# Last stage in sixteen chunks of 256 tokens, with bias products over 128 rows

### Which function is being tuned?

```python
# _L1_attn_ref, from the attended values on (res is the normalised, modulated x)
out = res + _lin(out, Wf, bf)
res2 = out
on = _ln(out, g2, b2)
ffn = _lin(jax.nn.relu(_lin(on, Wr1, br1)), Wr2, br2)
return res2 + ffn
# ...
x = x + ga * _L1_attn_ref(h, ...)
h = _layernorm(x, axis=-1) * (1 + cb) + sb
# _L1_ffn_ref: token mixing along the sequence, then
r = sigmoid(xr @ W_r.T)
k_act = square(relu(xk @ W_k.T))
out = r * (k_act @ W_v.T)
# ...
x = x + gb * out
```

### What was edited?

The last stage has its own `CHUNK = 256`, so it runs 16 chunks in 19 iterations. A chunk has two token tiles instead of four, so one pair (`PAIRS = 1`); operations over a chunk's tokens are 128x256 instead of 128x512, and the products into features (D, K) have 256 columns. The bias rows become a 128-row tile, zero outside its first two rows, and the ones a 128-row tile. Most of their preparation moves into the attention stage, on VectorE; what depends on the first bias through `Wr1` is left in iteration 0 of the last stage. VectorE's list loses the second `product` and the second `with_residual`. In the experts, the low part of `b2` gets 128 rows, the upper 64 of them zero.

```diff
 # experts
-                            pe.matmul(y_ps[d][:], b2[1][0:EXPERTS, d * P:(d + 1) * P], weight_t[0:EXPERTS, :],
-                                      start=False, stop=False)
+                            pe.matmul(y_ps[d][:], b2[1][:, d * P:(d + 1) * P], weight_t[:], start=False, stop=False)
...
 # attention, VectorE, in one step
                     if number == AHEAD_STEP + 1:
                         ahead.vector(vec)
+                        ahead.wait_small(vec)
+                        ahead.wait_identity(vec)
+                        tail.prepare(vec, bias_scratch[:], bias_high[:])
...
+def bias_split(vec, step, out, rows, high, low, ident, done):
+
+    vec.tensor_copy(high, rows).then_inc(step.semaphore, step.one())
+    step.wait()
+    vec.tensor_tensor(low, rows, high.bitcast(F32), ALU.subtract).then_inc(step.semaphore, step.one())
+    step.wait()
+    vec.tensor_scalar(low, low, ident[0:2, 1:2], None, ALU.mult).then_inc(step.semaphore, step.one())
+    step.wait()
+    vec.scalar_tensor_tensor(out, high.bitcast(F32), ident[0:2, 0:1], low, ALU.mult, ALU.add).then_inc(done, 1)
...
 # TailWeights
+        self.bias_rows, self.ones = sb("bias_rows", [P, 2 * DIM + hidden], F32R), sb("ones", [P, CHUNK], F32R)
+        self.b2 = pair("b2", [P, KT, 2])
+    def prepare(self, vec, scratch, high):
+
+        step = Steps(vec, self.bias_step)
+        vec.memset(scratch, 0.0).then_inc(self.bias_step, step.one())
+        step.wait()
+        vec.tensor_copy(self.bias_rows[:], scratch).then_inc(self.bias_step, step.one())
+        step.wait()
+        vec.memset(scratch[:, 0:CHUNK], 1.0).then_inc(self.bias_step, step.one())
+        step.wait()
+        vec.tensor_copy(self.ones[:], scratch[:, 0:CHUNK]).then_inc(self.bias_step, step.one())
...
+        bias_split(vec, step, self.bias_rows[0:2, place], self.bias[:, place], high, scratch[0:2, place], self.ident,
+                   self.bias_step)
 # stage_tail
+    CHUNK = 256
+    CT, CHUNKS = CHUNK // P, SEQ // CHUNK
...
-        bias, bias_rows, ones = w.bias, sb("bias_rows", [2, BIASES], F32R), sb("ones", [2, CHUNK], F32R)
+        bias, bias_rows, ones, b2 = w.bias, w.bias_rows, w.ones, w.b2
...
-                        pe.matmul(bank(kind, c, m)[:], bias_rows[:, place:place + P], ones[:], start=True, stop=False)
+                        pe.matmul(across(kind, c, m), bias_rows[:, place:place + P], ones[:, 0:CHUNK], start=True, stop=False)
...
-                pe.wait_ge(bias_step, 2)
-                for k in range(KT):
-                    mm = product3(pe, banks[BANKS - 1][0:2, :], cut(b2, slice(None), k), cut(w_r1, slice(None), k),
-                                  k == 0, k == KT - 1)
-                mm.then_inc(bias_full, 1)
+                def carry_bias():
+                    for k in range(KT):
+                        mm = product3(pe, banks[BANKS - 1][0:2, :], cut(b2, slice(None), k), cut(w_r1, slice(None), k),
+                                      k == 0, k == KT - 1)
+                    mm.then_inc(bias_full, 1)
...
                             turn("A", c0, k, attended[:, c0 * CT:(c0 + 1) * CT])
-                        if c0 == 0:
-                            pe.wait_ge(bias_ready, 1)
                     if c1 is not None:
                         pe.wait_ge(hat1_ready, CT * (c1 + 1))
+                        if c1 == 0:
+                            pe.wait_ge(bias_ready, 1)
...
                             to_tokens("B", c0, n, a_t, w_f, KT, F_BIAS)
+                        if c0 == 0:
+                            carry_bias()
...
+                    if c0 == 0:
+                        carried_bias()
...
-                    if c3 is not None:
-                        product(c3, 1)
...
-                    if c1 is not None:
-                        with_residual(c1, 1)
```

More of the change, by code:

```diff
@@ L1000, in first @@
                             spread_weights(0, q)
-                        sp.wait_ge(b2_step, 2)
+                        sp.wait_ge(b2_step, 3)
                         spread_weights(0, RING - 1)
@@ L1371, in first @@
                         own_step.wait()
-                        vec.tensor_tensor(b2[1][0:EXPERTS, :], b2_raw[0:EXPERTS], b2[0][0:EXPERTS, :].bitcast(F32),
+                        vec.tensor_tensor(b2[1][:], b2_raw, b2[0][:].bitcast(F32),
                                           ALU.subtract).then_inc(b2_step, own_step.one())
+                        own_step.wait()
+                        vec.tensor_scalar(b2[1][EXPERTS:P, :], b2[1][EXPERTS:P, :].bitcast(F32), 0.0, None,
+                                          ALU.mult).then_inc(b2_step, own_step.one())
                         own_step.wait()
@@ L1781, in stage_attention @@
         score_row, dots = sb("score_row", [P, HEAD_DIM]), sb("dots", [P, TILES, ROWS_V])
+        bias_scratch, bias_high = sb("bias_scratch", [P, 4 * DIM]), sb("bias_high", [2, 2 * DIM], F32R)
         max_ps = [room.ps(f"max{n}", [P, 512]) for n in range(HALVES)]
@@ L2145, in __init__ @@
         self.bias = sb("bias", [2, 2 * DIM + hidden])
+        self.bias_rows, self.ones = sb("bias_rows", [P, 2 * DIM + hidden], F32R), sb("ones", [P, CHUNK], F32R)
+        self.b2 = pair("b2", [P, KT, 2])
+        self.bias_step = self.room.sem("bias_step")
         self.mod_cols = sb("mod_cols", [P, MOD // P, BATCH])
@@ L2157, in loading @@
         return Loading(self.room, "load", self.loads, self.weights, staging, self.ident[:])
+    def prepare(self, vec, scratch, high):
[7 more added lines that the diff above has]
+        vec.tensor_copy(self.ones[:], scratch[:, 0:CHUNK]).then_inc(self.bias_step, step.one())
+        b2_now = self.cols[:, KT:2 * KT].unsqueeze(2).to_broadcast([P, KT, 2])
+        vec.tensor_copy(self.b2[0][:], b2_now).then_inc(self.bias_step, step.one())
+        step.wait()
+        vec.tensor_tensor(self.b2[1][:], b2_now, self.b2[0][:].bitcast(F32),
+                          ALU.subtract).then_inc(self.bias_step, step.one())
+        place = slice(0, 2 * DIM)
+        bias_split(vec, step, self.bias_rows[0:2, place], self.bias[:, place], high, scratch[0:2, place], self.ident,
+                   self.bias_step)
 def stage_tail(nc, attended, h_d, x_in, out_d, mod_d, w):
+    CHUNK = 256
+    CT, CHUNKS = CHUNK // P, SEQ // CHUNK
     HIDDEN = 2 * DIM
@@ L2193, in stage_tail @@
         f, k2 = room.pair("f", [P, HT, CHUNK]), room.pair("k2", [P, KT, CHUNK])
-        b2 = room.pair("b2", [P, KT, 2])
-        bias, bias_rows, ones = w.bias, sb("bias_rows", [2, BIASES], F32R), sb("ones", [2, CHUNK], F32R)
+        bias, bias_rows, ones, b2 = w.bias, w.bias_rows, w.ones, w.b2
         y = sb("y", [P, 2, 2, DIM])
@@ L2199, in stage_tail @@
         relu, square = sb("relu", [P, KT, CHUNK]), sb("square", [P, KT, CHUNK])
-        bias_hi, bias_low = (part[0:2, 0:2].rearrange("p a n -> p (a n)") for part in (f[0], mixed))
-        one = square[0:2, 0]
+        row_hi, row_low = (part[0:2, 0:HIDDEN // CHUNK].rearrange("p a n -> p (a n)") for part in (f[0], mixed))
         sig = sb("sig", [P, CT, DIM])
@@ L2213, in stage_tail @@
         a_hi_ready, a_ready = sem("a_hi_ready"), sem("a_ready")
-        r_ready, bias_step, bias_full, bias_ready = sem("r_ready"), sem("bias_step"), sem("bias_full"), sem("bias_ready")
+        r_ready, bias_full, bias_ready = sem("r_ready"), sem("bias_full"), sem("bias_ready")
         var_ready, root_ready = [sem(f"var_ready{n}") for n in range(2)], [sem(f"root_ready{n}") for n in range(2)]
@@ L2235, in by_tile, with across @@
             return bank(kind, c, n)[:].rearrange("p (t n) -> p t n", n=DIM)
+        def across(kind, c, n):
+            return bank(kind, c, n)[:, 0:CHUNK]
         def wait_full(engine, kind, c, n):
@@ L2367, in to_features @@
                         place = bias_at + m * P
-                        pe.matmul(bank(kind, c, m)[:], bias_rows[:, place:place + P], ones[:], start=True, stop=False)
+                        pe.matmul(across(kind, c, m), bias_rows[:, place:place + P], ones[:, 0:CHUNK], start=True, stop=False)
                     for k in range(KT):
-                        mm = product3(pe, bank(kind, c, m)[:], cut(weights, slice(None), k, slice(m * P, (m + 1) * P)),
+                        mm = product3(pe, across(kind, c, m), cut(weights, slice(None), k, slice(m * P, (m + 1) * P)),
                                       cut(moving, slice(None), k), k == 0 and bias_at is None, k == KT - 1)
@@ L2442, in a_high @@
                         wait_full(act, "A", c, k)
-                        act.activation(a_t[0][:, k], bank("A", c, k)[:], ACT.Copy).then_inc(a_hi_ready, 1)
+                        act.activation(a_t[0][:, k], across("A", c, k), ACT.Copy).then_inc(a_hi_ready, 1)
                 def normed(c):
@@ L2448, in normed @@
                         wait_full(act, "C", c, k)
-                        act.activation(b_t[0][:, k], bank("C", c, k)[:], ACT.Copy,
```

(24 more changed lines are left out.)

### What did one profiled run look like?

How to read it: one execution, slowest core, us unless ns; L and a number is a source line. 1 busy time by engine, 2 the same in 40 slices (tenths; PEclk the granted TensorE clock), 3 DMA queues, 4 the chain that set the end, 5 groups by cost and what they waited for, 6 DMA issues and landing times. The chain is left out here.

```text
span 3390.4 us, 54694 instructions
## 1 busy us (share of the span) xinstructions
PE 3131.4 (92%) x18342; PEld 2549.7 (75%) x18342; DVE 2250.4 (66%) x4898; ACT 1309.6 (39%) x1844; POOL 831.4 (25%) x823
## 2 busy tenths in 40 slices
PE   3998876999999999988699999999999999996997
PEld 2777764787787778766388888888888888885885
DVE  4776647687677768648666666666666666643775
ACT  1444424332232233225344444444444444441654
POOL 0111110000000000002034444444444444452344
PEclk7999987999999999987699999999999999997998
DMA  3000015233233323334400000000000000001110
GB/s 119 19 27 30 25 39 168 77 100 98 81 96 98 94 72 108 98 102 146 121 20 19 19 19 17 17 17 19 19 19 19 19 19 19 19 2 56 47 36 25
DMA packets 152219, 183.33 MB, mean 54 GB/s; under 512 B 33147, under 2 KB 95999, under 8 KB 152073
## 3 DMA queue, kind: packets, MB, share of 16 engines
q1 hardware_dynamic: 151352, 181.08, 17.3%
q10 hardware_dynamic: 720, 0.40, 0.1%
HBM read 148.46 MB, written 32.93 MB: 54 GB/s over the span
## 5 line engine op out<-in xcount | busy, mean ns | idle before, releaser
L1989 PEld LDWEIGHTS at_out<-at_values,at_prob 128*128 128x128 f32 x8192 | 999.4, 192 | 75.2 <-issue 2.8
L1989 PE MATMUL at_out<-at_values,at_prob 128*128 (+1 forms) x8192 | 1014.2, 276 | 0.0
L2056 DVE TENSOR_REDUCE at_half_max<-at_max 128x1 f32<-128x512 f32 x1024 | 658.8, 685 | 406.0 <-PE at_max L1954 400.3
L2031 ACT ACTIVATE at_prob<-at_score 128x1024 f32<-128x1024 f32 x512 | 524.3, 1024 | 725.7 <-PE at_score L1964 723.9
L1140 ACT ACTIVATE moe_hidden<-moe_hidden,moe_b 128x512 f32<-128x512 f32 x320 | 220.2, 690 | 653.5 <-PE moe_hidden L125 595.9
L1954 PE MATMUL at_max<-at_k_stack,at_q_stack 96*128 96x512 bf16 x1024 | 326.4, 388 | 29.0 <-DMA at_k_stack<-parts_dram 16.7
L1964 PE MATMUL at_score<-at_q_stack,at_k_stack 120*128 120x512 bf16 x1024 | 307.8, 381 | 0.4 <-ACT at_prob L2031 0.4
L1919 POOL TENSOR_TENSOR at_product<-at_mixed,at_weight 128x1024 f32<-128x1024 f32 x64 | 123.1, 1924 | 713.0 <-DVE at_weight L2112 713.0
L123 PE MATMUL moe_hidden<-moe_x_t_hi,moe_w_hi 128*128 128x512 f32 x640 | 256.4, 401 | 23.3 <-PEq L933 18.8
L123 PE MATMUL moe_y<-moe_scaled_hi,moe_w_hi 128*128 128x512 f32 x640 | 254.9, 398 | 0.0
L125 PE MATMUL moe_hidden<-moe_x_t_hi,moe_w_lo 128*128 128x512 f32 x640 | 254.0, 397 | 0.0
(11 more groups left out here) (384 smaller groups left out, 5090.7 us busy)
## 6 DMA issues: line engine op xcount, KB each, us to landing
moe_spread<-expert_weights_dram SPq DMA_DIRECT2D x512, 128.0 KB, 2.9
parts_dram<-pj_parts SPq DMA_DIRECT2D x16, 768.0 KB, 3.5
at_q_stack<-parts_dram SPq DMA_DIRECT2D x384, 32.0 KB, 1.7
at_k_stack<-parts_dram SPq DMA_DIRECT2D x384, 32.0 KB, 1.7
moe_x<-x_ga_dram SPq DMA_DIRECT2D x16, 512.0 KB, 4.3
moe_load_staging<-in_moe_w_dram SPq DMA_DIRECT2D x16, 512.0 KB, 4.8
ga_x_ln<-in_x_dram SPq DMA_DIRECT2D x4, 1024.0 KB, 5.9
ga_x_res<-in_x_dram SPq DMA_DIRECT2D x4, 1024.0 KB, 5.7
```

The lines of the kernel that those rows point to most:

```text
L1989: mm = pe.matmul(bank[:, place:place + V_USED], prob[head.half][:, j, t * P:(t + 1) * P], values[:, b * TILES + j, 0:V_USED], start=(j == ...
L2031: act.activation(prob[scoring.half][:, t], score_ps[t % 2][:], ACT.Exp).then_inc(prob_ready, 1)
L2056: vec.tensor_reduce(half_max[:, t, half:half + 1], max_ps[half][:], X_AXIS, ALU.max).then_inc(max_read, 1)
```

### What were the times without the change?

| what | us |
|---|---|
| median of 3 runs | 3395.03 (3394.73 to 3398.34) |
| the profiled execution's own time | 3392.39 |
| its span in the trace | 3390.4 |
| TensorE busy in the span | 3131.4 (92%) |
| VectorE busy in the span | 2250.4 (66%) |
| last stage: first matmul starts | 3072.18 |
| last stage: its fourth iteration, the first with all four groups, starts | 3152.89 |
| GpSimd, mean of `y*gate` and of `x+y` on two token tiles (128x512) | 1.42 and 1.29 |

### What was predicted before the run?

VectorE was to bound the last stage: 13 full iterations 217 us, filling and draining about 42 each, 301 in all, 17 less; experts 6 less, attention about 1 more: 22 less, 3372 us, 8 in 10 between 3342 and 3390.

### What happened to the run time?

New time over old: 1.0018, so close to no change.

The changed kernel takes 3399.28 us (median of 20 runs, 3396.27 to 3402.87) against 3392.81 us for the kernel before (20 runs, 3388.21 to 3398.60): a ratio of 1.0018, 95% interval 1.0011 to 1.0025. It is about 6 us slower, 0.2%, a small difference clear of noise. The prediction was 3372 us.

A forecast was written before the change was run, and what follows sets the result against it.

The forecast's parts named there:

- Full bias rows save about 4.6 us of TensorE time per 512 tokens: Last stage: 0.38 us saved in each of 8 pairs, about 0.4 in 4 wider ones, minus 0.4 for halving wide products.
- VectorE binds the new iteration, at 16.7 us: Last stage, full iteration of 256 tokens: VectorE work 14.8 us plus waits, against TensorE's 13.8; 13 iterations take 217 us.
- its fixed cost of about 0.15 us an instruction: VectorE instructions carry about 0.15 us each besides their elements: 0.68 for 512, 1.21 for 1024.
- The sum of instructions: VectorE's work per 512 tokens in the last stage: 24.5 + 3 + 2 = 29.5 us, 14.8 per new iteration.
- Filling and draining halve, to about 42 us each: Last stage: filling from 81 us and draining from 79 to about 42 each, the entry's 6 to 9 us bias chain gone.
- The experts gain 6 us: Experts: four to five exposed switches of about 0.2 us go in each of 8 chunks, 6 us less.
- The preparation costs the attention about 1 us: Attention stage: the preparation adds about 1 us.
- The way to the other side: Last stage: VectorE's waits stretch a full iteration to 18.5 us, cancelling filling and draining savings, about 3396 us; slower 0.05.

### Why was the prediction wrong?

The prediction said 3372 us, 22 us less than before; the measured kernel is about 6 us slower (3399.28 against 3392.81, ratio 1.0018). The main cause: with 256 tokens per chunk a full iteration of the last stage (one with all four groups of steps) is set by VectorE's serial chain, at 17.57 us, and not by TensorE, which is busy for 14.5 of them. The 13 full iterations take 229.8 us where five wide ones took 160.3, or 35.1 us per 512 tokens against 31.75, and that gives back all that filling (the iterations ahead of them) and draining (those behind) saved, 42 and 28 us. The stage stays at 318 us, and some microseconds are added ahead of it. With the chunk alone put back to 512 the kernel took 3355.96 us, ratio 0.9878 (0.9861 to 0.9894).

The forecast was 22 us less, and the traces have 8 us more. Of these 30 us between them about 17 lie in the stage (13 in the full iterations, 7 in draining, less 2 in filling), 7 in the experts and 3 in the preparation; the last 3, in a projection whose code is unchanged, are no error of the prediction.

Point by point:

- *Full bias rows save about 4.6 us of TensorE time per 512 tokens.* Right. A bias product and the one behind it now start 0.11 to 0.12 us apart instead of taking 0.31 each, and with the wide chunk kept TensorE's busy time in a full iteration fell from 31.75 to 26.9 us, the iteration to 27.67. The Trainium skill, "TensorEngine Tiling (Array Packing)", section "Key Properties", says that changing the tiling mode drains TensorE; the price of going to two rows and back, about 0.4 us a time, agrees with that, though no run here shows the mode itself.
- *VectorE binds the new iteration, at 16.7 us: 14.8 of work, summed up by instructions, and 1.9 of waits.* The engine was right, and its fixed cost of about 0.15 us an instruction too (416 ns for 256 columns, 692 for 512). The size was off, and this is the step that failed: 17.57 us. The sum of instructions gave no price to this: the mix, VectorE's operation that blends each token with the one before it and reads two operands from SBUF, meets GpSimd's two operations on the second gate, which read SBUF too. Two mixes took 2.85 us instead of 0.97. With those GpSimd operations cut to two columns (the output then lacks the second residual in the others) the iteration fell to 15.81 us and the kernel to 3371.55 us (ratio 0.9922, 0.9906 to 0.9939). That this is the time forecast is chance: the iteration is shorter than forecast there, and the gain in the experts is missing. Nor did VectorE's work come near the forecast by merit, at 15.06 us against 14.8: without the collision it was 13.17, and the waits were 2.5 us, not 1.9. The Trainium skill, "SBUF — State Buffer", section "Who interferes with whom", says that a VectorE instruction with two SBUF inputs contends with a GpSimd one that reads SBUF, the later one being held until the other ends. The trace agrees: GpSimd's two, which had started first, took 1.29 and 1.36 us, about as long as the like two on the first gate (1.31 and 1.29), the mixes took 2.85 us, and subtractions with one operand from PSUM kept their 0.4 us beside GpSimd's operations on the first gate.
- *Why the collision didn't show before.* It was there: with the same GpSimd work cut in the old kernel, VectorE's busy time fell by 2 us per full iteration, which stayed at 31.76 us, as TensorE covered it. Only draining, where TensorE waits anyway, got 11.3 us shorter, some 3 of them by the cut operations themselves. The 24.5 us of VectorE's work from which the sum began thus held 2 us of the collision per 512 tokens, 1.0 per new iteration, where it then came to 1.9. The old trace shows it as busy time of the mix: 1104 ns each before, 749 with the GpSimd operations cut there (x20 between 3153 and 3311 us, x19 between 3150 and 3300).

```profile
L2643 DVE SCALAR_TENSOR_TENSOR tl_mixed<-tl_h_t,tw_cols,tl_before 128x512 f32<-128x512 f32 x20 | 22.1, 1104 | 6.4 <-ACT tl_before L2496 5.4
```
```profile
L2643 DVE SCALAR_TENSOR_TENSOR tl_mixed<-tl_h_t,tw_cols,tl_before 128x512 f32<-128x512 f32 x19 | 14.2, 749 | 5.4 <-ACT tl_before L2496 4.3
```

- *The rest of the iteration.* Without the collision 15.81 us is still 2.0 more than half of 27.67. The chain holds pieces that don't halve with the chunk, such as two GpSimd roots (1.01 us each with the wide chunk, 0.7 now), each with five VectorE steps of 0.16 to 0.17 behind it. How the 2.0 us split among them was not tested, nor whether another order of VectorE's list would shorten the chain.
- *Filling and draining halve, to about 42 us each.* Filling did, from 81.5 to 39.7, though only the second half of that comes from the halving: with the wide chunk and the full bias rows it took 61.0. Draining fell from 77.0 to 48.9 only. The collision has a part in that, as draining took 43.4 with the GpSimd operations cut (2.1 us of the difference are the cut operations themselves); the rest was not tested.
- *The experts gain 6 us, as the switches to the 64-row products and back are exposed.* They gained 0.5. TensorE gets through the four bias products 0.5 to 0.6 us sooner, and the first product on the scaled values then waits for VectorE, 3.0 us in all and not at all before. In the second chunk, before and then after, it starts at almost the same time, now behind an idle stretch of 0.43 us:

```profile
675.25 0.50 PE L123 MATMUL moe_y<-moe_scaled_hi,moe_w_hi 128*128 128x512 f32 x1
```
```profile
675.21 0.50 PE L123 MATMUL moe_y<-moe_scaled_hi,moe_w_hi 128*128 128x512 f32 x1 [0.43 <-DVE moe_scaled_lo L1338]
```

- *The preparation costs the attention about 1 us.* It cost 4.3 or somewhat more. It was put into an early step in which TensorE already waited for VectorE's maxima, and that wait grew from 2.9 to 8.5 us. The experts' entry took another 1.2 us.
- *The way to the other side.* The prediction named it: an iteration stretched by VectorE's chain, 18.5 us for about 3396. The mechanism came true; it was given too small a chance. That the time is as near to 3396 is in part luck, as the iteration was 0.9 us shorter than that, and the experts, draining and the preparation made up the difference.

### What carries over to other kernels?

Halving a pipeline's chunk about halves the work of the engine that binds, but not the chain of the engine next in line (here TensorE's work per iteration went from 26.9 to 14.5 us, the iteration from 27.7 to 17.6): add up that chain, waits on other engines included, before counting on shorter filling and draining. When it comes onto the critical path, price each VectorE instruction by what GpSimd runs at that moment, as collisions that were free under a busy TensorE are then paid: here some 1.8 us in each of 13 iterations. And try the parts of a change apart: here the full bias rows, with their preparation and the experts' part, were worth 1.2% and the halving cost 1.4%.

### What was not expected of the hardware?

The granted clock rose sooner with full bias rows. Between 3100 and 3120 us, early in filling, these are before, changed, and changed with two-row biases (28, 20 and 21 us into their stages at the start of the window):

```profile
3100.00:3120.00 20.00, 18.59 (x53) 12.12 (x53) 6.74 (x20) 3.65 (x7) 1.01 (x1) 0.64 0.09 26
```
```profile
3100.00:3120.00 20.00, 14.68 (x120) 13.83 (x119) 12.46 (x44) 10.31 (x27) 3.97 (x4) 1.00 0.05 14
```
```profile
3100.00:3120.00 20.00, 18.40 (x83) 15.19 (x82) 6.46 (x24) 3.51 (x9) 3.61 (x4) 0.66 0.02 7
```

With two-row products TensorE was busier by its records (18.6 and 18.4 us of 20, for 53 and 83 matmuls against 120) at a mean granted clock of 0.64 and 0.66, between its two levels, 1.2 and 2.4 GHz; with full rows it was at 1.00, and at 0.98 with the chunk of 512. A second trace with the old filling (the old kernel with the GpSimd operations cut) has 0.50. It goes with the 13 us that the two-row biases put back into filling. Which caused which was not tested.
